# An order of its own for the last step of a fused attention kernel: all tiles of the last group transposed in one row, both output projections at the end

## The chip, the core and the metric

The kernel runs on one core of a Trainium2 chip. The metric is the time of one execution on the device, in microseconds. The reader needs five instruction streams of the core: TensorE (PE: matrix products, with PEld for its weight loads), VectorE (DVE), ScalarE (ACT), GpSimd (POOL) and SyncE (SP, which here issues transfers only). They run side by side and wait for each other through semaphores. TensorE writes its results to eight banks of PSUM; VectorE and ScalarE read them there.

## The reference, cut to what matters

Four residual layers in a row on x of shape (8, 128, 512): a linear layer with routed low-rank adapters, a gated MLP with low-rank adapters, a linear layer chosen per batch, and an attention layer. The change lies in the attention layer:

```
q = rope(rmsnorm(x @ Wq)); k = rope(rmsnorm(x @ Wk)); v = x @ Wv
k_all = concat(k_cache[block_table], k); v_all = concat(v_cache[block_table], v)
scores = q . k_all / sqrt(128)            # 32 query heads, 8 key heads, 640 keys
scores = where(valid, scores, -1e30)
o = softmax(scores) @ v_all               # (8, 128, 32 * 128)
x = x + o @ Wo
```

## The kernel before

The attention layer is cut into 32 steps (one batch and one pair of key heads each), and each step into two groups, one for each key head. A group has four query heads of 128 tokens and 640 keys, that is, five key tiles of 128. The 64 groups are numbered i; the last step holds groups 62 (even, s = 0) and 63 (odd, s = 1). Everything runs in single precision that is split in a high and a low part, so each product is three matrix products: high by high, low by high, high by low.

For a group the work goes like this, with the names of the code:

- `score` (TensorE, L1048 to L1050) makes the scores of one query head, six products of 320 columns, in PSUM banks 0 and 1 or 2 and 3 by turns. `mask_scores` (VectorE, L1924) adds the mask and finds the maximum. `exp_scores` (ScalarE, L1439) makes the exponentials and their sum. `invert_sum` (VectorE, L1929) inverts the sum and `scale_probs` (GpSimd, L648) scales the head's probabilities.
- `turn_probs` (TensorE, L1065) transposes one key tile of all four heads, four products with the identity, into bank 4 or 5. `high_probs` (ScalarE, L1445) copies the bank to `pt_h`, `low_probs` (VectorE, L1935) writes the rest to `pt_l`. There are two tiles of each.
- `weigh` (TensorE, L1080 to L1083) multiplies the turned tile with the values: two products with `pt_h`, one with `pt_l`, added up in bank 6 over the five tiles.
- `high_o` (ScalarE, L1517) and `low_o` (VectorE, L1940) split the group's output into `o_h` and `o_l`. `project_out` (TensorE, L761 to L763) multiplies it with the output weights, twelve products of 512 columns into bank 7, and `add_out` (VectorE, L1947) adds that bank to the accumulated output `acc`. SyncE stores a batch's part of `acc` once its last group is added (L555).

Nothing is scheduled by a program: the order on each engine is written out by hand in `half_even` and `half_odd`, once for TensorE, ScalarE, VectorE and GpSimd each. The scores of group i + 1 are made during group i, and the output projection of group i during group i + 1. In the last step there are no further queries and keys to make, so the branches for them fall away and the rest stays in the common order. GpSimd's order is not touched by the change.

Of the kernel before, what the change touches and what calls it, by code (L numbers as in the profile page):

```python
# [48 lines left out]
def build(nc, a, out, x3_dram, turn_dram, b_dram, bd_dram):  # L49
# [224 lines left out]
    with ExitStack() as ctx:  # L274
# [163 lines left out]
        def _(sp):  # L438
# [316 lines left out]
        def _(pe):  # L755
# [297 lines left out]
            def turn_probs(i, s, t):  # L1053
                if t == 1:
                    queries = min(i + 2, GROUPS) if isinstance(i, int) else i + 2
                    pe.wait_ge(q_low, queries)
                else:
                    wait(pe, pt_low, KT * i + t - (t > 0))
                    if is_step(i, 0) and t == 0:
                        pe.wait_ge(x3_low, NB)  # L1060
                c = key_tile(t) * P
                for h in range(REP):
                    if t == 0:
                        pe.wait_ge(prob_ready, 4 * i + h + 1)
                    mm = pe.transpose(ps[:, PT[t % 2], h * T:(h + 1) * T], prob[s][:, h, c:c + P], ident[:])  # L1065
                mm.then_inc(pt_full, 1)

            def weigh(i, m, par, s, t):

                if t == 0:  # L1070
                    wait(pe, o_taken, i)
                    pe.wait_ge(vn_low, m + 1)
                    vh, vl = vn_h[par][:, s], vn_l[par][:, s]
                else:
                    if t == 1:
                        pe.wait_ge(vc_low, i + 1)
                    vh, vl = v_h[s][:, key_tile(t)], v_l[s][:, key_tile(t)]
                x = (s + t) % 2
                pe.wait_ge(pt_high, KT * i + t + 1)
                pe.matmul(ps[:, OB], vh, pt_h[x][:], start=t == 0, stop=False)  # L1080
                pe.matmul(ps[:, OB], vl, pt_h[x][:], start=False, stop=False)  # L1081
                pe.wait_ge(pt_low, KT * i + t + 1)
                pe.matmul(ps[:, OB], vh, pt_l[x][:], start=False, stop=t == KT - 1).then_inc(pv_done, 1)  # L1083

            def project_out(i, s, new, *before):
# [5 lines left out]
                for semaphore, value in before:  # L1091
                    pe.wait_ge(semaphore, value)
                mm = split_products(ps[:, PJ], ([(o_h[:, h], o_l[:, h], w_h[u][:, h], w_l[u][:, h])
                                                 for h in range(REP)], True, True))
                mm.then_inc(out_projected, 1)

# [59 lines left out]
            def half_odd(i, n, par, scores, queries, out_rows, keys):  # L1156
# [26 lines left out]
                if keys:  # L1183
                    project_kv(*keys)

            def step(n, par, phase, k):
                last = not more(n, 1)
                i, m = 2 * n, n + 1
                first = isinstance(n, int) and n == 0
                if more(n, 1):  # L1190
# [13 lines left out]

            over_steps(pe, step)
            project_out(GROUPS - 1, 1, None, (out_added, GROUPS - 1))


        @block.scalar
        def _(act_e):  # L1210
# [231 lines left out]
            def high_probs(i, s, t):  # L1442
                act_e.wait_ge(pt_full, KT * i + t + 1)
                wait(act_e, pv_done, KT * i + t - 1)
                act_e.copy(pt_h[(s + t) % 2][:], ps[:, PT[t % 2]]).then_inc(pt_high, 1)  # L1445

# [67 lines left out]
            def high_o(i):  # L1514
                act_e.wait_ge(pv_done, KT * (i + 1))
                wait(act_e, out_projected, i)
                act_e.copy(o_h[:].rearrange("p h t -> p (h t)"), ps[:, OB]).then_inc(o_high, 1)  # L1517

# [35 lines left out]
            def half_odd(i, v, k, phase, blk, keys):  # L1554
# [39 lines left out]
            def step(n, par, phase, k):  # L1594
                last = not more(n, 1)
                m = n + 1
# [8 lines left out]
        def _(dve):  # L1605
# [325 lines left out]
            def low_probs(i, s, t):  # L1931
                dve.wait_ge(pt_high, KT * i + t + 1)
                wait(dve, pv_done, KT * i + t - 1)
                x = (s + t) % 2
                dve.tensor_tensor(pt_l[x][:], ps[:, PT[t % 2]], pt_h[x][:].bitcast(F32), ALU.subtract).then_inc(pt_low, 1)  # L1935

            def low_o(i):
                dve.wait_ge(o_high, i + 1)
                wait(dve, out_projected, i)
                dve.tensor_tensor(o_l[:].rearrange("p h t -> p (h t)"), ps[:, OB],  # L1940
                                  o_h[:].rearrange("p h t -> p (h t)").bitcast(F32), ALU.subtract).then_inc(o_taken, 1)
# [110 lines left out]
            def half_odd(i, scores, queries, out_rows, phase, blk, keys):  # L2052
# [36 lines left out]
                for u, c in splits(phase, 1)[3]:  # L2089
                    split_piece(u, c, blk)  # L2090

            def step(n, par, phase, k):
                last = not more(n, 1)
                i, m = 2 * n, n + 1
# [70 lines left out]
```

## Time and profile before

| what | value |
|---|---|
| median of 3 runs | 1380.13 us (1379.16 to 1380.27) |
| the profiled execution's own time | 1381.46 us |
| its span, first to last instruction | 1379.5 us |
| TensorE busy | 1357.7 us, 98% of the span |
| VectorE, ScalarE, GpSimd busy | 70%, 61%, 48% |
| mean granted TensorE clock | 0.997 |

The span is nearly filled by TensorE. The only slices of the span in which it is busy for less than nine tenths are the first and the last, each some 34 us long. The last step begins at 1346.3 us. All times below are microseconds from the start of the span.

### The profile page before, as it was taken

To read this page: it belongs to the slowest core of one execution; us is meant where nothing else is said; L and a number is where in the kernel's file an instruction comes from. 1 tells how busy PE (TensorE), PEld (TensorE's weight loads), DVE (VectorE), ACT (ScalarE), POOL (GpSimd) and SP (SyncE) were. 2 spreads that over 40 slices of the span, in tenths; PEclk is the share of its full clock that TensorE was granted. 3 is DMA by queue.
4 is the path that set the end of the run, shared out by engine and by line. 5 is a ranking of instruction groups with operands and counts; after the bars stand their busy time and mean duration, and the time that the engine had idled before them with its cause. 6 is when DMAs were issued, how large, how long until landed. Compare 5 with 4: busy or idle time off the path is not lost.

```text
span 1379.5 us, 27510 instructions
## 1 busy us (share of the span) xinstructions
PE 1357.7 (98%) x7600; PEld 1172.5 (85%) x7600; DVE 960.4 (70%) x2053; ACT 841.8 (61%) x2198; POOL 667.7 (48%) x857
## 2 busy tenths in 40 slices
PE   7999999999999999999999999999999999999997
PEld 7888899987888888888888888888888888888886
DVE  5754465678667678876667787766767877667774
ACT  3432244367666667776666677666666777666663
POOL 3010200046655556665555666555556666555552
PEclk9999999999999999999999999999999999999999
DMA  6446225443222224322222333222223342222210
GB/s 221 137 135 187 80 77 183 138 142 115 59 55 54 55 77 124 87 85 57 55 56 56 90 113 117 55 56 55 57 65 112 95 118 55 56 57 55 56 52 16
DMA packets 128626, 121.22 MB, mean 88 GB/s; under 512 B 86849, under 2 KB 108482, under 8 KB 125426
## 3 DMA queue, kind: packets, MB, share of 16 engines
q1 hardware_dynamic: 119338, 81.55, 21.3%
q0 software_dynamic: 7984, 33.73, 7.7%
q10 hardware_dynamic: 1152, 4.19, 0.7%
q8 instruction: 61, 1.00, 0.3%
q14 instruction: 91, 0.75, 0.2%
HBM read 111.01 MB, written 13.50 MB: 90 GB/s over the span
## 4 chain that ended last, share of the span: by engine, by line
PE 74%; DVE 1%; ACT 1%; issue 0%; ACTq 0%
PE ps L761 11%; PE ps L763 10%; PE ps L762 10%; PE ps L1065 10%; PE ps L1083 5%; PE ps L1080 5%; PE ps L1048 5%; PE ps L1049 5%; PE ps L1050 5%; PE ps L1081 5%; PE ps L1032 2%; PE ps L1019 0%; DVE w_l L1854 0%; ACT w_h L1381 0%; DVE o_l L1940 0%
## 5 line engine op out<-in xcount | busy, mean ns | idle before, releaser
L648 POOL TENSOR_SCALAR prob<-prob,rden 128x640 f32<-128x640 f32 x256 | 216.4, 851 | 209.0 <-DVE rden L1929 208.6
L1445 ACT CAST pt_h<-ps 128x512 fp32r<-128x512 f32 x320 | 184.8, 589 | 215.7 <-PE ps L1065 215.4
L1935 DVE TENSOR_TENSOR pt_l<-ps,pt_h 128x512 fp32r<-128x512 f32 x320 | 217.4, 688 | 120.0 <-ACT pt_h L1445 120.0
L1439 ACT ACTIVATE prob<-ps,negmax 128x640 f32<-128x640 f32 x256 | 206.1, 805 | 70.9 <-DVE negmax L1924 70.9
L1924 DVE CUSTOM_DVE_ANT_0 ps<-ps,mask,rs_q 128x640 f32<-128x640 f32 x256 | 226.0, 884 | 16.2 <-PE ps L1050 16.2
L1065 PE MATMUL ps<-ident,prob 128*128 128x128 f32 x1280 | 183.1, 273 | 1.1 <-POOL prob L648 1.0
L1065 PEld LDWEIGHTS ps<-ident,prob 128*128 128x128 f32 x1280 | 155.8, 141 | 28.4 <-POOL prob L648 2.2
L1048 PE MATMUL ps<-k_h,q_h 128*128 128x320 f32 x512 | 168.2, 329 | 2.5 <-ACT prob L1439 1.4
L761 PE MATMUL ps<-w_h,x_hl 128*128 128x512 f32 x384 | 159.1, 414 | 0.2 <-DVE w_l L1854 0.2
L1050 PE MATMUL ps<-k_h,q_l 128*128 128x320 f32 x512 | 158.2, 309 | 0.0
L1049 PE MATMUL ps<-k_l,q_h 128*128 128x320 f32 x512 | 158.0, 309 | 0.0
L763 PE MATMUL ps<-w_h,x_hl 128*128 128x512 f32 x384 | 150.9, 393 | 0.0
L762 PE MATMUL ps<-w_l,x_hl 128*128 128x512 f32 x384 | 149.9, 390 | 0.0
L643 POOL TENSOR_TENSOR part_s<-q_raw,turn 128x512 f32<-128x512 f32 x62 | 80.2, 1293 | 96.1 <-ACT q_raw L1412 96.1
L655 POOL TENSOR_TENSOR k_l<-kc,k_h 128x512 fp32r<-128x512 f32 x64 | 82.6, 1291 | 70.8 <-ACT k_h L1451 70.8
L761 PE MATMUL ps<-w_h,o_h 128*128 128x512 f32 x256 | 106.8, 417 | 3.5 <-DVE o_l L1940 1.9
L1080 PE MATMUL ps<-pt_h,v_h 128*128 128x512 f32 x256 | 106.5, 416 | 0.8 <-ACT pt_h L1445 0.8
L1083 PE MATMUL ps<-pt_l,v_h 128*128 128x512 f32 x256 | 102.5, 400 | 0.3 <-DVE pt_l L1935 0.3
L1048 PEld LDWEIGHTS ps<-k_h,q_h 128*128 128x128 f32 x512 | 96.4, 188 | 7.1 <-DVE q_l L1876 4.2
L1081 PE MATMUL ps<-pt_h,v_l 128*128 128x512 f32 x256 | 100.9, 394 | 0.0
L763 PE MATMUL ps<-w_h,o_l 128*128 128x512 f32 x256 | 100.7, 393 | 0.0
L762 PE MATMUL ps<-w_l,o_h 128*128 128x512 f32 x256 | 100.4, 392 | 0.0
(272 smaller groups left out, 3179.9 us busy)
## 6 DMA issues: line engine op xcount, KB each, us to landing
kc<-in_k_cache SPq DMA_DIRECT2D x512, 32.0 KB, 1.8
vc<-in_v_cache SPq DMA_DIRECT2D x512, 32.0 KB, 1.8
x_hl<-x_scratch POOLq DMA_DIRECT2D x30, 512.0 KB, 3.8
w_raw<-in_w SPq DMA_DIRECT2D x8, 1024.0 KB, 5.0
turn<-turn_scratch SPq DMA_DIRECT2D x31, 256.0 KB, 2.7
w_raw<-in_wq POOLq DMA_DIRECT2D x6, 1024.0 KB, 5.9
w_raw<-in_wo POOLq DMA_DIRECT2D x6, 1024.0 KB, 5.7
w_gu<-in_w_gu SPq DMA_DIRECT2D x11, 512.0 KB, 3.8
```

The lines of the kernel that those rows point to most:

```text
L648: pool.tensor_scalar(prob[s][:, h], prob[s][:, h], rden[:, s, h:h + 1], 1.0, ALU.mult, ALU.mult).then_inc(prob_ready, 1)
L761: pe.matmul(to, ah, bh, start=pairs[1] and n == 0, stop=False)
L762: pe.matmul(to, ah, bl, start=False, stop=False)
L763: mm = pe.matmul(to, al, bh, start=False, stop=pairs[2] and n == len(pairs[0]) - 1)
L1048: pe.matmul(to, q_h[s][:, h], k_h[s][:, cols], start=True, stop=False)
L1049: pe.matmul(to, q_h[s][:, h], k_l[s][:, cols], start=False, stop=False)
L1050: mm = pe.matmul(to, q_l[s][:, h], k_h[s][:, cols], start=False, stop=True)
L1065: mm = pe.transpose(ps[:, PT[t % 2], h * T:(h + 1) * T], prob[s][:, h, c:c + P], ident[:])
L1439: act_e.activation(prob[s][:, h], s_ps[:, h % 2, 0:KEYS], ACT.Exp, bias=negmax[:, s, h:h + 1], scale=-1.0, accum_out=den[:, s, h:h + 1]).t ...
L1445: act_e.copy(pt_h[(s + t) % 2][:], ps[:, PT[t % 2]]).then_inc(pt_high, 1)
L1924: dve.tensor_tensor_reduce(x, x, mask[par][:], rs_q[:, s, h:h + 1], 3.4e38, ALU.add, ALU.min, negmax[:, s, h:h + 1]).then_inc(masked, 1)
L1935: dve.tensor_tensor(pt_l[x][:], ps[:, PT[t % 2]], pt_h[x][:].bitcast(F32), ALU.subtract).then_inc(pt_low, 1)
```

## The change

The last step leaves `half_even` and `half_odd` and gets a function of its own, `last_step`, on TensorE, ScalarE and VectorE.

- The third and fourth score of group 63 come earlier: ahead of the third and the fourth transposed tile of group 62.
- The fourth score is masked on VectorE in front of the low part of the fourth tile of group 62, where it stood behind the split of that group's output. The second score is masked ahead of the addition of group 61's projection.
- The five tiles of group 63 are transposed in one row, into banks 5, 0, 1, 2 and 3 (the last four are the banks of the scores), and then weighed in one row. For the third of them the split halves go to the query tiles of group 62, `q_h[0]` and `q_l[0]`; the other four keep to the two `pt` pairs.
- The output projection of group 62 moves behind all that, and that of group 63 follows it in the same bank without a new start. Both are added with one `add_out`. Group 63's split output goes to `q_h[1]` and `q_l[1]`, so it need not wait for the projection of group 62 to release `o_h` and `o_l`.

```diff
+        def pt_bank(i, t):
+            return (PT[1], 0, 1, 2, 3)[t] if i == GROUPS - 1 else PT[t % 2]
...
+        def pt_tiles(i, s, t):
+            if i == GROUPS - 1 and t == 2:
+                return tuple(q[0][:].rearrange("p h t -> p (h t)") for q in (q_h, q_l))
+            x = (s + t + int(i == GROUPS - 1 and t > 2)) % 2
+            return pt_h[x][:], pt_l[x][:]
...
+        def out_tiles(i):
+            return (q_h[1], q_l[1]) if i == GROUPS - 1 else (o_h, o_l)
...
-                sp.wait_ge(out_added, HB * (STEPS - NB + b + 1))
+                sp.wait_ge(out_added, HB * (STEPS - NB + b + 1) - int(b == NB - 1))
...
-                else:
+                elif i < GROUPS - 1 or t == 0:
                     wait(pe, pt_low, KT * i + t - (t > 0))
...
+                mm = split_products(ps[:, PJ], ([(oh[:, h], ol[:, h], w_h[u][:, h], w_l[u][:, h])
+                                                 for h in range(REP)], i < GROUPS - 1, i != GROUPS - 2))
+                if i != GROUPS - 2:
+                    mm.then_inc(out_projected, 1)
...
+            def last_step(n, par):                      # TensorE
+                i = 2 * n
+                score(i + 1, n, par, 1, 0)
+                score(i + 1, n, par, 1, 1)
+                turn_probs(i, 0, 0)
+                turn_probs(i, 0, 1)
+                project_out(i - 1, 1, None, (q_roped, 2 * n + 2))
+                weigh(i, n, par, 0, 0)
+                score(i + 1, n, par, 1, 2)
+                turn_probs(i, 0, 2)
+                weigh(i, n, par, 0, 1)
+                score(i + 1, n, par, 1, 3)
+                turn_probs(i, 0, 3)
+                weigh(i, n, par, 0, 2)
+                turn_probs(i, 0, 4)
+                weigh(i, n, par, 0, 3)
+                weigh(i, n, par, 0, 4)
+                for t in range(KT):
+                    turn_probs(i + 1, 1, t)
+                for t in range(KT):
+                    weigh(i + 1, n, par, 1, t)
+                project_out(i, 0, None, (out_added, i))
+                project_out(i + 1, 1, None)
...
-            project_out(GROUPS - 1, 1, None, (out_added, GROUPS - 1))
...
-                wait(act_e, pv_done, KT * i + t - 1)
+                wait(act_e, pv_done, KT * i + t - (1 if i < GROUPS - 1 or t < 2 else 2))
...
+            def last_step(n, par):                      # ScalarE
+                i = 2 * n
+                high_probs(i, 0, 0)
+                high_probs(i, 0, 1)
+                high_v(n, par, 1)
+                exp_scores(i + 1, 1, 0)
+                exp_scores(i + 1, 1, 1)
+                for t in range(2, KT):
+                    high_probs(i, 0, t)
+                    if t < REP:
+                        exp_scores(i + 1, 1, t)
+                high_o(i)
+                for t in range(KT):
+                    high_probs(i + 1, 1, t)
+                high_o(i + 1)
...
-                dve.wait_ge(out_projected, i + 1)
-                wait(dve, out_added, i)
+                dve.wait_ge(out_projected, min(i + 1, GROUPS - 1))
+                wait(dve, out_added, min(i, GROUPS - 2))
```

VectorE, last step, group 62 from the third tile on. Before (`pt_l` is the low part of a tile, the two ISA rows are `mask_scores`):

```order
L1929 RECIPROCAL rden<-den 128x1 [waits exp_done]
L1935 TENSOR_TENSOR pt_l_112<-ps,pt_h_110 128x512 [waits pv_done,pt_high]
L1935 TENSOR_TENSOR pt_l_113<-ps,pt_h_111 128x512 [waits pv_done,pt_high]
L1929 RECIPROCAL rden<-den 128x1 [waits exp_done]
L1935 TENSOR_TENSOR pt_l_112<-ps,pt_h_110 128x512 [waits pv_done,pt_high]
L1924 ISA ps,negmax<-ps,mask_78,rs_q 128x640 [waits scored]
L1924 ISA negmax 128x1
L1940 TENSOR_TENSOR o_l<-ps,o_h 128x512 [waits out_projected,o_high]
L1924 ISA ps,negmax<-ps,mask_78,rs_q 128x640 [waits scored]
L1924 ISA negmax 128x1
L1929 RECIPROCAL rden<-den 128x1 [waits exp_done] x2
```

The same engine and place after the change:

```order
L1985 ISA ps,negmax<-ps,mask_78,rs_q 128x640 [waits scored]
L1985 ISA negmax 128x1
L1996 TENSOR_TENSOR pt_l_112<-ps,pt_h_110 128x512 [waits pv_done,pt_high]
L1990 RECIPROCAL rden<-den 128x1 [waits exp_done]
L1985 ISA ps,negmax<-ps,mask_78,rs_q 128x640 [waits scored]
L1985 ISA negmax 128x1
L1996 TENSOR_TENSOR pt_l_113<-ps,pt_h_111 128x512 [waits pv_done,pt_high]
L1990 RECIPROCAL rden<-den 128x1 [waits exp_done]
L1996 TENSOR_TENSOR pt_l_112<-ps,pt_h_110 128x512 [waits pv_done,pt_high]
L1990 RECIPROCAL rden<-den 128x1 [waits exp_done]
L2003 TENSOR_TENSOR o_l<-ps,o_h 128x512 [waits out_projected,o_high]
```

Both remaining masks moved ahead of the low parts that they followed, and the inversion of the fourth sum now stands behind the low part of the fifth tile.

TensorE, where the tiles of group 63 begin (`prob1`), before; the first three rows are the end of group 62's projection:

```order
6668 L761 MATMUL ps<-w_h4_72,o_h_100 128x512
6669 L762 MATMUL ps<-w_l4_74,o_h_100 128x512
6670 L763 MATMUL ps<-w_h4_72,o_l_101 128x512
6671 L1065 MATMUL ps<-ident_75,prob1_99 128x128 [waits prob_ready,pt_low]
6672 L1065 MATMUL ps<-ident_75,prob1_99 128x128 [waits prob_ready] x3
6673 L1065 MATMUL ps<-ident_75,prob1_99 128x128 [waits q_low]
6674 L1065 MATMUL ps<-ident_75,prob1_99 128x128 x3
6675 L1080 MATMUL ps<-pt_h1_111,vn_h1_126 128x512 [waits pt_high,vn_low,o_taken]
6676 L1081 MATMUL ps<-pt_h1_111,vn_l1_127 128x512
6677 L1083 MATMUL ps<-pt_l1_113,vn_h1_126 128x512 [waits pt_low]
6678 L1065 MATMUL ps<-ident_75,prob1_99 128x128 [waits pt_low]
6679 L1065 MATMUL ps<-ident_75,prob1_99 128x128 x3
```

The same place after the change:

```order
6656 L1095 MATMUL ps<-pt_h0_110,v_h0_132 128x512 [waits pt_high]
6657 L1096 MATMUL ps<-pt_h0_110,v_l0_134 128x512
6658 L1098 MATMUL ps<-pt_l0_112,v_h0_132 128x512 [waits pt_low]
6659 L1080 MATMUL ps<-ident_75,prob1_99 128x128 [waits prob_ready,pt_low]
6660 L1080 MATMUL ps<-ident_75,prob1_99 128x128 [waits prob_ready] x3
6661 L1080 MATMUL ps<-ident_75,prob1_99 128x128 [waits q_low]
6662 L1080 MATMUL ps<-ident_75,prob1_99 128x128 x15
6663 L1095 MATMUL ps<-pt_h1_111,vn_h1_126 128x512 [waits pt_high,vn_low,o_taken]
6664 L1096 MATMUL ps<-pt_h1_111,vn_l1_127 128x512
6665 L1098 MATMUL ps<-pt_l1_113,vn_h1_126 128x512 [waits pt_low]
6666 L1095 MATMUL ps<-pt_h0_110,v_h1_133 128x512 [waits pt_high,vc_low]
```

The twenty transposes now follow the weighed fifth tile of group 62 directly, and no projection stands between them.

TensorE at the end of the program, before:

```order
6693 L1080 MATMUL ps<-pt_h1_111,v_h1_133 128x512 [waits pt_high]
6694 L1081 MATMUL ps<-pt_h1_111,v_l1_102 128x512
6695 L1083 MATMUL ps<-pt_l1_113,v_h1_133 128x512 [waits pt_low]
6696 L761 MATMUL ps<-w_h0_60,o_h_100 128x512 [waits out_added,o_taken]
6697 L762 MATMUL ps<-w_l0_62,o_h_100 128x512
```

After, from the last weighed tile on:

```order
6675 L1095 MATMUL ps<-pt_h0_110,v_h1_133 128x512 [waits pt_high]
6676 L1096 MATMUL ps<-pt_h0_110,v_l1_102 128x512
6677 L1098 MATMUL ps<-pt_l0_112,v_h1_133 128x512 [waits pt_low]
6678 L776 MATMUL ps<-w_h4_72,o_h_100 128x512 [waits out_added,o_taken]
6679 L777 MATMUL ps<-w_l4_74,o_h_100 128x512
```

The row behind the last weighed tile was the projection of group 63 (weights `w_h0`) and is now that of group 62 (weights `w_h4`), whose split output is older; the twelve products of group 63 follow it.

## Rows read from the trace of the kernel before

**Rows 1.** The page's chain that ended last, by engine, shares of the span.

```profile
PE 74%; DVE 1%; ACT 1%; issue 0%; ACTq 0%
```

**Rows 2.** Windows: start:end, length, busy (count) per engine, clock, DMA share, GB/s.

```profile
1352.49:1376.40 23.91, 20.83 (x96) 15.23 (x94) 10.48 (x23) 8.14 (x17) 3.21 (x4) 0.93 0.03 11
```

**Rows 3.** Timeline of TensorE: start, us, engine, line, operation, count [idle before <-releaser].

```profile
1346.88 0.30 PE L1048 MATMUL ps<-k_h,q_h 128*128 128x320 f32 x1
...
1347.75 0.31 PE L1048 MATMUL ps<-k_h,q_h 128*128 128x320 f32 x1
...
1352.25 0.40 PE L1083 MATMUL ps<-pt_l,vn_h 128*128 128x512 f32 x1
...
1352.49 0.60 PE L1065 MATMUL ps<-ident,prob 128*128 128x128 f32 x4
...
1352.84 0.48 PE L1080 MATMUL ps<-pt_h,v_h 128*128 128x512 f32 x1
```

**Rows 4.** Timeline of TensorE: the four long waits of the last step.

```profile
1355.00 0.50 PE L1080 MATMUL ps<-pt_h,v_h 128*128 128x512 f32 x1 [0.77 <-ACT pt_h L1445]
...
1360.32 0.51 PE L761 MATMUL ps<-w_h,o_h 128*128 128x512 f32 x1 [0.53 <-DVE o_l L1940]
...
1364.53 0.47 PE L1080 MATMUL ps<-pt_h,vn_h 128*128 128x512 f32 x1 [0.33 <-ACT pt_h L1445]
...
1371.75 0.59 PE L761 MATMUL ps<-w_h,o_h 128*128 128x512 f32 x1 [1.40 <-DVE o_l L1940]
```

**Rows 5.** Timeline of the end of the program.

```profile
1369.85 0.50 PE L1083 MATMUL ps<-pt_l,v_h 128*128 128x512 f32 x1
1370.38 0.59 ACT L1517 CAST o_h<-ps 128x512 fp32r<-128x512 f32 x1 [1.32 <-PE ps L1083]
1371.00 0.69 DVE L1940 TENSOR_TENSOR o_l<-ps,o_h 128x512 fp32r<-128x512 f32 x1 [1.21 <-ACT o_h L1517]
...
1375.50 0.39 PE L761 MATMUL ps<-w_h,o_h 128*128 128x512 f32 x1
...
1375.95 0.40 PE L763 MATMUL ps<-w_h,o_l 128*128 128x512 f32 x1
1376.39 0.69 DVE L1947 TENSOR_TENSOR acc<-ps,acc 128x512 f32<-128x512 f32 x1 [4.69 <-PE ps L763]
```

**Rows 6.** Timeline of VectorE, ScalarE and GpSimd around two masked scores.

```profile
1351.63 0.80 ACT L1439 ACTIVATE prob<-ps,negmax 128x640 f32<-128x640 f32 x1 [1.20 <-DVE negmax L1924]
...
1352.32 0.19 ACT L1439 ACTIVATION_READ_ACCUMULATOR prob<-ps,negmax 128x1 f32 x1
...
1352.61 0.88 DVE L1924 CUSTOM_DVE_ANT_0 ps<-ps,mask,rs_q 128x640 f32<-128x640 f32 x1
...
1353.41 0.16 DVE L1929 RECIPROCAL rden<-den 128x1 f32<-128x1 f32 x1
1353.58 0.80 ACT L1439 ACTIVATE prob<-ps,negmax 128x640 f32<-128x640 f32 x1 [1.07 <-DVE negmax L1924]
...
1353.68 0.80 POOL L648 TENSOR_SCALAR prob<-prob,rden 128x640 f32<-128x640 f32 x1 [1.88 <-DVE rden L1929]
...
1354.37 1.06 ACT L1445 CAST pt_h<-ps 128x512 fp32r<-128x512 f32 x2
1354.98 1.29 DVE L1935 TENSOR_TENSOR pt_l<-ps,pt_h 128x512 fp32r<-128x512 f32 x2 [1.41 <-ACT pt_h L1445]
```

**Rows 7.** Windows, columns as in the second group: clock is the third number from the right.

```profile
292.10:295.50 3.40, 2.63 (x18) 1.94 (x16) 3.35 (x7) 3.22 (x13) 3.23 (x4) 1.00 0.17 40
...
1368.30:1371.70 3.40, 2.05 (x8) 0.84 (x6) 1.67 (x3) 1.17 (x2) 0.00 (x0) 1.00 0.00 0
1371.70:1375.10 3.40, 3.35 (x8) 2.60 (x9) 0.00 (x0) 0.00 (x0) 0.00 (x0) 0.55 0.00 0
```

**Rows 8.** Timeline of TensorE: a row of transposes in an earlier stretch.

```profile
292.82 0.60 PE L948 MATMUL ps<-ident,acc 128*128 128x128 f32 x4
```

More of the change, by code:

```diff
@@ L1064, in turn_probs @@
                         pe.wait_ge(prob_ready, 4 * i + h + 1)
-                    mm = pe.transpose(ps[:, PT[t % 2], h * T:(h + 1) * T], prob[s][:, h, c:c + P], ident[:])
+                    mm = pe.transpose(ps[:, pt_bank(i, t), h * T:(h + 1) * T], prob[s][:, h, c:c + P], ident[:])
                 mm.then_inc(pt_full, 1)
@@ L1077, in weigh @@
                     vh, vl = v_h[s][:, key_tile(t)], v_l[s][:, key_tile(t)]
-                x = (s + t) % 2
+                high, low = pt_tiles(i, s, t)
                 pe.wait_ge(pt_high, KT * i + t + 1)
-                pe.matmul(ps[:, OB], vh, pt_h[x][:], start=t == 0, stop=False)
-                pe.matmul(ps[:, OB], vl, pt_h[x][:], start=False, stop=False)
+                pe.matmul(ps[:, OB], vh, high, start=t == 0, stop=False)
+                pe.matmul(ps[:, OB], vl, high, start=False, stop=False)
                 pe.wait_ge(pt_low, KT * i + t + 1)
-                pe.matmul(ps[:, OB], vh, pt_l[x][:], start=False, stop=t == KT - 1).then_inc(pv_done, 1)
+                pe.matmul(ps[:, OB], vh, low, start=False, stop=t == KT - 1).then_inc(pv_done, 1)
             def project_out(i, s, new, *before):
@@ L1188, in step @@
                 i, m = 2 * n, n + 1
-                first = isinstance(n, int) and n == 0
+                if last:
+                    return last_step(n, par)
+                first = n == 0
                 if more(n, 1):
@@ L1443, in high_probs @@
                 act_e.wait_ge(pt_full, KT * i + t + 1)
[L1444 to L1445 removed]
+                wait(act_e, pv_done, KT * i + t - (1 if i < GROUPS - 1 or t < 2 else 2))
+                act_e.copy(pt_tiles(i, s, t)[0], ps[:, pt_bank(i, t)]).then_inc(pt_high, 1)
             def high_k(m, par, s):
@@ L1515, in high_o @@
                 act_e.wait_ge(pv_done, KT * (i + 1))
-                wait(act_e, out_projected, i)
-                act_e.copy(o_h[:].rearrange("p h t -> p (h t)"), ps[:, OB]).then_inc(o_high, 1)
+                if i < GROUPS - 1:
+                    wait(act_e, out_projected, i)
+                act_e.copy(out_tiles(i)[0][:].rearrange("p h t -> p (h t)"), ps[:, OB]).then_inc(o_high, 1)
             def half_even(i, v, k, phase, blk):
@@ L1592, in half_odd @@
                     square_k(keys[0])
+            def last_step(n, par):
[13 more added lines that the diff above has]
+                high_o(i + 1)
             def step(n, par, phase, k):
+                if not more(n, 1):
+                    return last_step(n, par)
                 last = not more(n, 1)
@@ L2090, in half_odd, with last_step @@
                     split_piece(u, c, blk)
+            def last_step(n, par):
+                i, scores = 2 * n, (2 * n + 1, n, par, 1)
+                low_probs(i, 0, 0)
+                low_probs(i, 0, 1)
+                mask_scores(*scores, 0)
+                mask_scores(*scores, 1)
+                add_out(i - 1, (n - 1) % NB)
+                invert_sum(i + 1, 1, 0)
+                mask_scores(*scores, 2)
+                low_probs(i, 0, 2)
+                invert_sum(i + 1, 1, 1)
+                mask_scores(*scores, 3)
+                low_probs(i, 0, 3)
+                invert_sum(i + 1, 1, 2)
+                low_probs(i, 0, 4)
+                invert_sum(i + 1, 1, 3)
+                low_o(i)
+                for t in range(KT):
+                    low_probs(i + 1, 1, t)
+                low_o(i + 1)
             def step(n, par, phase, k):
+                if not more(n, 1):
+                    return last_step(n, par)
                 last = not more(n, 1)
```

18 lines of the change are left out of this document (9 added, 9 removed).

## The prediction, made before the changed kernel ran

> **What bounds the kernel now.** First comes the page's chain that ended last: 74% of the span is on TensorE and 1% each on VectorE and ScalarE [rows 1], so time is won only where TensorE stands still or runs slowly. The reader is to see next how much of that lies in the stretch that the change reorders. From 1352.49, where the first weighed tile of group 62 is issued, to 1376.40, where TensorE ends, the window is 23.9 us long at a mean clock of 0.93 [rows 2]. The next views are the timeline's waits in it and the clock's windows.
>
> The work of that stretch, at full clock: a score is six products and takes 1347.75 - 1346.88 = 0.87 us. A transposed tile takes 1352.84 - 1352.49 = 0.35 us [rows 3]. A product of 512 columns takes (1375.95 - 1375.50) / 2 = 0.226 us [rows 5], so a weighed tile (three) takes 0.68 and a projection (twelve) 2.71. The stretch holds 2 scores, 8 transposed tiles, 9 weighed tiles and 2 projections: 1.74 + 2.80 + 6.12 + 5.42 = 16.1 us. It lasts to the last product's start plus one cadence, 1375.95 + 0.23 = 1376.18, so 23.7 us. Some 7.6 us are waits, restarts and slow clock. The largest are these. The four long waits are 0.77, 0.53, 0.33 and 1.40 [rows 4]. These idle times count from modelled ends; by starts, the last one is 1371.75 - (1369.85 + 0.23) = 1.67. The clock falls behind it, to 0.55 in the window from 1371.70 [rows 7]. From 1371.75 to 1375.50 [rows 4, 5] there are nine starts, 3.75 us where full clock gives 9 x 0.226 = 2.03, so the low level costs 1.7 us.
>
> **The change, part by part.** The work of TensorE stays the same; the sum is a walk down its new order, with the moments at which the other engines hand over. The rules for them: a mask frees VectorE after 0.80 us, and its exponential starts 0.97 after it. An exponential frees ScalarE after 0.79, and its sum is ready after 0.88. GpSimd scales a head in 0.80 and starts 0.27 after the inversion began. A high part frees ScalarE after 0.48 and its low part starts 0.61 after it, frees VectorE after 0.60 and is ready after 0.69 [rows 6]. From a tile's first transpose to its high part I take 0.64, the 0.60 of the row [rows 3] and a handover of 0.04 (1370.38 against 1369.85 + 0.50 [rows 5]).
>
> *Scores ahead of the tiles.* The third score needs the first one's exponentials: 1351.63 + 0.88 = 1352.51 [rows 6], so TensorE waits 0.07 and starts at 1352.56. Then it is score to 1353.43, third tile to 1353.78, weighed tile to 1354.46, score to 1355.33, fourth tile to 1355.69, weighed tile to 1356.37, fifth tile to 1356.72. VectorE masks the third score at about 1353.63 and the fourth at 1355.54. ScalarE makes the third high part at 1354.07 and the third exponential at 1354.60, the fourth pair at 1355.98 and 1356.51. No weighed tile up to here waits: the 0.77 of before goes. What is late next is the fourth tile's low part, behind the fourth mask: it starts at 1356.60 and is ready at 1357.29, so the third product of that weighed tile waits 0.18. The fifth high part waits for the fourth exponential and starts at 1357.30. TensorE waits 0.36 for it (to 1357.94, by the 0.64 from high part to product) and 0.28 for its low part, and is through at 1359.0 with a restart.
>
> *Five tiles in a row.* The fourth sum is ready at 1357.40, but its inversion stands behind the low part of the fifth tile (1357.92 to 1358.52). So it starts at 1358.52. GpSimd scales from 1358.79 to 1359.59, and TensorE, after the transposes of three heads, waits some 0.34 for the fourth head of the first tile. Before, the same chain lay beside the projection of group 62; that cover is gone. The 17 transposes left take 1.7 us (the row's 0.35 is 0.09 each; single starts inside it are (0.60 - 0.27) / 3 = 0.11 apart, 0.27 being one transpose), to 1361.3. Beside them ScalarE and VectorE split group 62's output (1359.2 to 1360.5) and then the tiles: lows ready at 1361.3, 1361.9 and 1362.5; the fourth, whose buffer waits for the first weighed tile, at about 1363.5, the fifth at 1364.2. TensorE wants them at 1361.7, 1362.4, 1363.1, 1363.8 and 1364.5. None is late, by 0.3 us at the least. The five weighed tiles end at 1364.7.
>
> *Both projections at the end.* The first needs nothing young. The split of group 63's output (0.62 + 0.69 by [rows 5]) starts at 1364.9 and ends at 1366.2, under the first projection, which runs to 1367.4. So the handover of 1.67 us costs nothing, and it would be the bound only if the split took twice as long. The second projection ends at 1370.1. One addition and one store follow as before; the addition fewer lies off the path. SyncE's queue holds only the waiting store, which starts on the single addition. The new tiles, banks and semaphore counts cost nothing: same shapes, same engines.
>
> *Sum.* Work 16.1, waits 0.07 + 0.18 + 0.36 + 0.28 + 0.34 = 1.2, restarts and slower transposes 0.3, together 17.6 us against 23.7. Gain 6.1 us, at full clock. Low end of my own waits, none at all: gain 7.3. High end, twice as long: gain 4.9. Against the execution it is read from this gives 1381.46 - 6.1 = 1375.4. That execution is 1.3 us above the median of the timed runs. The fall of the clock at its end costs 1.7 and needs TensorE to have been idle at the wrong moment, so the timed runs may lack it: then the gain against 1380.13 is 4.4, giving 1375.7. If they have it, 1374.0. I take 1375.4.
>
> **The clock among the transposes.** The clock's two levels are 1.2 and 2.4 GHz. In the 3.4 us before it fell at the end TensorE had issued 8 products and then waited for the split; from 292.10 to 295.50 it issued 18, and the clock stayed at 1.00 [rows 7]. Of these, 14 were transposes, in four rows of the timeline, the first at 292.82 [rows 8]. The new order has a thinner stretch than that: from 1357.6 to 1361.3 TensorE issues 3 weighing products, 20 transposes and about 1 us of nothing. "TensorE: Matmul & The Clock Gate" of the Trainium skill says in its Part 4 that the full clock level does not engage for transposes. By that rule the new order falls to the low level in or behind this stretch (rival 1). The trace of before has no such long row of transposes and leaves it open.
>
> **Rivals.**
> 1. The clock falls at about 1361, among or behind the transposes, and comes back as it did at the end of before. Price as read there, 1.7 us: gain 4.4, time 1377.1. For it: the stretch is thin. Against: 14 transposes at 1.00 [rows 7, 8]. It depends on the moment, so not each run need show it. Chance 0.25.
> 2. A handover becomes the bound. The inversion behind the fifth low part, and the two buffers for tiles four and five, each have slack of 0.3 us or less. With two of them late by 0.7 the gain is 4.7, time 1376.8. Chance 0.08.
> 3. The end isn't TensorE's: stores or another queue set it and nothing moves, 1380.1. Against: the addition starts 0.04 after the last product's end [rows 5]. Chance 0.03.
> 4. Slower: the clock falls at 1361 and stays low to the end, since the weighed tiles begin with waits. 15 + 24 products at 0.417 (3.75 / 9) instead of 0.226 cost 7.4 us, less the gain of 6.1: 1381.46 + 1.3 = 1382.8, and with my own waits twice as long 1384.0. It decides from some 32 slow products on. Against: behind 1371.70 the level was back after nine starts [rows 4, 5, 7]. Chance 0.02.
> 5. The change doesn't do what it says: an order held back by a wait on one semaphore. The tiles of group 63 keep only waits that are long fulfilled. With rival 3.
>
> **How the numbers follow.** Forecast 0.62, with its own range 1374.0 to 1376.6. The 8 in 10 must take in 1377.1 of rival 1, with 0.4 for a run basis without the old fall: 1373.7 to 1377.5. Below 1373.7 would need no wait at all. This kernel's measurement can tell 0.2%, that is 2.8 us, from no change. Within it (1377.4 to 1382.9) lie rival 3, and the part of rival 1 in which the old runs had no fall and the new ones do (1380.13 - 4.4 + 1.7 = 1377.4, half above): 0.10. Faster 0.88, slower 0.02.
>
> **What would show it.** In the profile after, TensorE's last product should start at about 1370 and the addition at 1370.4; no wait above 0.5 us should stand between the last weighed tile and the end; the third product of the fourth and both halves of the fifth weighed tile of group 62 should wait; the first tile of group 63 should wait for GpSimd by some 0.3 us. Windows from 1361 to 1365 at 1.00 speak for the forecast, one near 0.5 for rival 1. The prediction is wrong if the two projections are not back to back, or if the clock falls for the whole tail.

## The result and the profile after

| what | before | after |
|---|---|---|
| median (range, runs) | 1379.58 us (1379.16 to 1380.27, 9) | 1375.87 us (1375.19 to 1376.56, 9) |
| ratio, 95% interval | | 0.997 (0.9961 to 0.9978) |
| profiled execution, its span | 1381.46, 1379.5 us | 1376.56, 1374.6 us |
| first score of the last step starts | 1346.34 | 1346.95 |
| last product starts | 1375.95 | 1371.06 |
| from the one to the other | 29.6 us | 24.1 us |

The kernel is faster by 3.7 us, 0.3%. The forecast was 1375.4, its range 1373.7 to 1377.5. The last row of the table is the measure used from here on, the *tail*: it holds everything that the change touches. Where the last step starts differs from profile to profile, between 1345.26 and 1346.95 in the thirteen profiles of this study, with no relation to the edits, which all come later. So two profiles are compared by their tails, not by their spans.

TensorE's timeline of the kernel after around the early scores, with the row that answers to the first of [rows 4], the weighed third tile, at 1356.52:

```profile
1353.18 0.41 PE L1063 MATMUL ps<-k_h,q_h 128*128 128x320 f32 x1
...
1354.16 0.60 PE L1080 MATMUL ps<-ident,prob 128*128 128x128 f32 x4
...
1354.51 0.48 PE L1095 MATMUL ps<-pt_h,v_h 128*128 128x512 f32 x1
1354.83 0.39 PE L1096 MATMUL ps<-pt_h,v_l 128*128 128x512 f32 x1
...
1355.30 0.30 PE L1063 MATMUL ps<-k_h,q_h 128*128 128x320 f32 x1
...
1356.17 0.60 PE L1080 MATMUL ps<-ident,prob 128*128 128x128 f32 x4
1356.52 0.48 PE L1095 MATMUL ps<-pt_h,v_h 128*128 128x512 f32 x1
...
1357.65 0.47 PE L1095 MATMUL ps<-pt_h,v_h 128*128 128x512 f32 x1
1357.97 0.39 PE L1096 MATMUL ps<-pt_h,v_l 128*128 128x512 f32 x1
1358.19 0.48 PE L1098 MATMUL ps<-pt_l,v_h 128*128 128x512 f32 x1
1358.77 0.50 PE L1095 MATMUL ps<-pt_h,v_h 128*128 128x512 f32 x1
1359.10 0.39 PE L1096 MATMUL ps<-pt_h,v_l 128*128 128x512 f32 x1
1359.50 0.50 PE L1098 MATMUL ps<-pt_l,v_h 128*128 128x512 f32 x1
```

No row here carries a bracketed wait any more: the weighed third tile starts 0.35 us behind its transposes, the length of a transposed tile. What is left shows in the starts. The fifth weighed tile starts at 1358.77 where 1358.19 + 0.23 = 1358.42 was possible, so it waits 0.35, and its last product comes 0.40 after the one before it, 0.17 late.

The row of transposes and the chain to the fourth head, VectorE and GpSimd included:

```profile
1359.36 0.15 DVE L1990 RECIPROCAL rden<-den 128x1 f32<-128x1 f32 x1
...
1359.61 0.80 POOL L663 TENSOR_SCALAR prob<-prob,rden 128x640 f32<-128x640 f32 x1 [0.52 <-DVE rden L1990]
1359.83 2.70 PE L1080 MATMUL ps<-ident,prob 128*128 128x128 f32 x20
...
1362.29 0.48 PE L1095 MATMUL ps<-pt_h,vn_h 128*128 128x512 f32 x1
```

GpSimd is through at 1360.41, 0.58 behind the start of the row, and the row fills 2.46 us up to the next product.

The end, which answers to [rows 5]:

```profile
1365.84 0.39 PE L776 MATMUL ps<-w_h,o_h 128*128 128x512 f32 x1
1366.04 0.59 ACT L1560 CAST q_h<-ps 128x512 fp32r<-128x512 f32 x1 [1.43 <-PE ps L1098]
...
1366.66 0.69 DVE L2003 TENSOR_TENSOR q_l<-ps,q_h 128x512 fp32r<-128x512 f32 x1 [1.33 <-ACT q_h L1560]
...
1368.57 0.39 PE L776 MATMUL ps<-w_h,q_h 128*128 128x512 f32 x1
...
1371.06 0.39 PE L778 MATMUL ps<-w_h,q_l 128*128 128x512 f32 x1
1371.49 0.69 DVE L2010 TENSOR_TENSOR acc<-ps,acc 128x512 f32<-128x512 f32 x1 [4.14 <-PE ps L778]
```

The split of group 63's output runs from 1366.04 to 1367.35 under the projection of group 62, and the second projection takes over at 1368.57 without a gap. From 1365.84 to 1371.06 there are 23 steps from start to start, 0.227 us each. The clock, in windows that answer to [rows 7]:

```profile
1346.95:1371.30 24.35, 24.11 (x130) 19.85 (x130) 13.27 (x27) 12.20 (x31) 7.96 (x10) 1.00 0.03 11
1358.00:1361.40 3.40, 3.16 (x18) 1.95 (x17) 1.64 (x5) 1.88 (x6) 1.60 (x2) 1.00 0.00 0
1361.40:1364.80 3.40, 3.40 (x22) 2.96 (x21) 2.74 (x5) 2.16 (x5) 0.00 (x0) 1.00 0.00 0
```

It stays at its upper level, 2.4 GHz, through the whole last step.

### The profile page after: what moved, and what is told of

The parts are those of the page before. It is cut to its first block, busy times and chain, and to the rows that moved or that the text cites. A ratio compares the mean times of both kernels' runs of the same rounds, so it can differ in the third digit from the quotient of the medians.

```text
span 1374.6 us, 27505 instructions
## 1 busy us (share of the span) xinstructions
PE 1354.9 (99%) x7600; PEld 1171.5 (85%) x7600; DVE 959.2 (70%) x2052; ACT 840.7 (61%) x2198; POOL 666.2 (48%) x857
## 4 chain that ended last, share of the span: by engine, by line
PE 74%; DVE 1%; ACT 1%; issue 0%; POOLq 0%; POOL 0%
PE ps L776 11%; PE ps L778 10%; PE ps L777 10%; PE ps L1080 10%; PE ps L1098 5%; PE ps L1063 5%; PE ps L1065 5%; PE ps L1064 5%; PE ps L1095 5%; PE ps L1096 5%; PE ps L1047 2%; PE ps L1034 0%; DVE w_l L1915 0%; ACT w_h L1423 0%; DVE ps L1985 0%
## 5 line engine op out<-in xcount | busy, mean ns | idle before, releaser
L1064 PEld LDWEIGHTS ps<-k_l,q_h 128*128 128x128 f32 x512 | 96.6, 189 | 2.4
```

What stands on the lines that cost most here:

```text
L1064: pe.matmul(to, q_h[s][:, h], k_l[s][:, cols], start=False, stop=False)
```

## The experiments

Each is an edit of one of the two kernels. *Tail* is the measure above, taken from the profile of that run. The diffs show TensorE's part, where the other engines follow it, and leave out buffers and counts that only go along.

### Is the fall of the clock part of the time before?

The kernel before, unchanged.

> The kernel before, run again, so that each run shows its mean clock. The profiled execution had two stretches at the low level (mean clock 0.997), one near 313 us and one in the last projection; the kernel after had one (0.999). Theory 1, the fall at the end depends on the moment: most timed runs show 0.999 or 1.000, those with 0.997 are some 1.7 us longer, median about 1379.6. Theory 2, it belongs to the order of the work: nearly all runs show 0.997 or 0.998, and it is part of the 1379.6.

Measured: 1379.81 us (11 runs); ten runs have a mean clock of 1.000, one 0.999. Of the 32 runs of the kernel before that stood beside this kernel and the next three, 20 show 1.000 (mean 1379.47 us), 5 show 0.999, 4 show 0.998 and 3 show 0.997 (mean 1381.19). The profile of this run has the waits of [rows 4], but no fall in the last step, and a tail of 28.0 us. TensorE's timeline of it behind the long wait, and the windows before and behind that point:

```profile
1372.16 0.50 PE L761 MATMUL ps<-w_h,o_h 128*128 128x512 f32 x1 [1.40 <-DVE o_l L1940]
...
1374.32 0.39 PE L761 MATMUL ps<-w_h,o_h 128*128 128x512 f32 x1
```

```profile
1368.70:1372.10 3.40, 2.06 (x8) 0.85 (x6) 1.67 (x3) 1.17 (x2) 0.00 (x0) 1.00 0.00 0
1372.10:1375.50 3.40, 3.00 (x12) 2.17 (x12) 0.31 (x2) 0.00 (x0) 0.00 (x0) 1.00 0.00 0
```

TensorE had done the same ahead of the wait as in [rows 7], eight products and then 1.40 us of nothing, and here the clock did not fall. So the order of the work does not decide by itself whether the clock falls, as theory 1 has it; what does is not shown. The fall costs 1.6 us in the tail (29.6 against 28.0): the nine steps from 1371.75 to 1375.50 took 3.75 us, and here the same nine, from 1372.16 to 1374.32, take 2.16. In the time the three runs at 0.997 are 1.7 us longer than those at 1.000 (1381.19 against 1379.47). The profile that the prediction was read from, at 0.997, had a second fall near 313 us, and runs at 0.999 average 1379.71, so 1.5 us of that would belong to the fall at the end, if the other runs had theirs where the profiles do. It is one of the few executions that had the fall at the end. At full clock the change takes 28.0 - 24.1 = 3.9 us from the tail.

### One half at a time

The first half alone keeps the early scores and masks and puts the rest back as it was before:

```diff
                 weigh(i, n, par, 0, 4)
-                for t in range(KT):
-                    turn_probs(i + 1, 1, t)
-                for t in range(KT):
-                    weigh(i + 1, n, par, 1, t)
-                project_out(i, 0, None, (out_added, i))
-                project_out(i + 1, 1, None)
+                project_out(i, 0, None, (out_added, i))
+                turn_probs(i + 1, 1, 0)
+                turn_probs(i + 1, 1, 1)
+                for t in range(KT):
+                    weigh(i + 1, n, par, 1, t)
+                    if t + 2 < KT:
+                        turn_probs(i + 1, 1, t + 2)
+                project_out(i + 1, 1, None, (out_added, i + 1))
```

> Only the first half of the change: scores and masks of group 62 early, but the projection of group 62 before the tiles of group 63, which are turned and weighed by twos as before. Measure: from the first score of the last step to the start of the last product (before 29.6 us, of it 1.7 from the low clock; after 24.1). Theory (the halves need each other): TensorE waits about 1.6 us for the split of group 62's output, which the last score covered in part, and the end is as before: 28.3 us at full clock, 30.0 with the fall; time within 1 us of before. Rival (the early scores are worth something alone): 26 to 27 us, 1377.5 to 1378.5.

Measured: 1381.95 us (1379.91 to 1383.59, 10 runs), ratio to before 1.0015 (1.0006 to 1.0024); tail 31.7 us. TensorE's timeline of this kernel behind the weighed fifth tile, and windows around the two falls in its last step:

```profile
1359.70 0.67 PE L774 MATMUL ps<-w_h,o_h 128*128 128x512 f32 x1 [1.40 <-DVE o_l L2003]
...
1363.45 0.39 PE L774 MATMUL ps<-w_h,o_h 128*128 128x512 f32 x1
```

```profile
1356.00:1359.90 3.90, 2.40 (x9) 1.10 (x8) 1.94 (x5) 1.61 (x4) 1.60 (x2) 1.00 0.00 0
1359.90:1363.30 3.40, 3.40 (x9) 2.63 (x9) 0.00 (x0) 0.00 (x0) 0.00 (x0) 0.50 0.00 0
...
1373.50:1376.90 3.40, 3.40 (x9) 2.63 (x8) 0.00 (x0) 0.00 (x0) 0.00 (x0) 0.50 0.00 0
```

The wait stands where it was expected, in front of the projection of group 62, which no score covers any longer. The clock fell twice. The nine steps behind the first wait take 3.75 us (1359.70 to 1363.45), 1.6 more than at full clock, and the last projection runs from 1372.74 to 1376.95, 4.21 us where the kernel before at full clock needs 2.61, again 1.6. So the tail without the falls is 31.7 - 3.2 = 28.5, where 28.3 was expected. The early scores alone gain nothing, and they add a second place where the clock can fall.

The second half alone has group 62 in the order of before on all three engines:

```diff
                 weigh(i, n, par, 0, 0)
-                score(i + 1, n, par, 1, 2)
                 turn_probs(i, 0, 2)
                 weigh(i, n, par, 0, 1)
-                score(i + 1, n, par, 1, 3)
                 turn_probs(i, 0, 3)
                 weigh(i, n, par, 0, 2)
                 turn_probs(i, 0, 4)
+                score(i + 1, n, par, 1, 2)
                 weigh(i, n, par, 0, 3)
                 weigh(i, n, par, 0, 4)
+                score(i + 1, n, par, 1, 3)
                 for t in range(KT):
                     turn_probs(i + 1, 1, t)
```

> Only the second half of the change: group 62 in the order of before, then the five tiles of group 63 in one row and both projections at the end. Theory: behind the fourth score TensorE waits for mask, exponential, inversion and scaling, some 3.5 us, with no projection over it; then row, weighing and projections run without a wait. First score to last product 27.3 us at full clock, 29.0 if the clock falls behind the wait: against before at full clock (27.9) a gain of 0.6 us only, or a loss of 1. Rival (the end is what matters, the early scores are not needed): 24.5 us, time within 0.5 us of the kernel after.

Measured: 1380.32 us (1379.24 to 1382.78, 10 runs), ratio 1.0005 (0.9996 to 1.0015); tail 29.1 us with one fall in it. TensorE's timeline and windows of this kernel:

```profile
1359.69 0.38 PE L1080 MATMUL ps<-ident,prob 128*128 128x128 f32 x2
...
1362.15 0.33 PE L1080 MATMUL ps<-ident,prob 128*128 128x128 f32 x1 [2.08 <-POOL prob L663]
...
1363.24 3.20 PE L1080 MATMUL ps<-ident,prob 128*128 128x128 f32 x17 [0.76 <-POOL prob L663]
```

```profile
1360.60:1364.00 3.40, 1.08 (x8) 0.90 (x9) 0.76 (x4) 1.27 (x3) 1.59 (x2) 1.00 0.00 0
1364.00:1367.40 3.40, 3.40 (x16) 3.21 (x14) 1.89 (x3) 1.27 (x3) 0.00 (x0) 0.50 0.00 0
```

The row of transposes starts at 1359.69 with two heads and gets its fourth at 1363.24, 3.5 us later, as the theory has it: mask, exponential, inversion and scaling lie in between. None of the ten runs has a mean clock above 0.999. The fall in the profile costs 1.7 us: the 17 transposes from 1363.24 take 2.86 us to the next product and the three products behind them 1.39, where at full clock 17 transposes take 1.77 (in the last version below) and the three products 0.78 (in the kernel after). At full clock the first half is worth 28.0 - 28.5 = -0.5 us and the second 28.0 - 27.4 = 0.6 us. Both together are worth 3.9. Each half opens a wait that the other closes: the projection which the second half moves away had covered the chain behind the late scores, and the early scores make that cover needless.

### The cover of the last handover

```diff
+                project_out(i, 0, None, (out_added, i))
                 for t in range(KT):
                     weigh(i + 1, n, par, 1, t)
-                project_out(i, 0, None, (out_added, i))
                 project_out(i + 1, 1, None)
```

> The kernel after with one move: the projection of group 62 stands between the turned row and the weighing, so nothing covers the split of group 63's output at the end. Theory (the cover of the last handover is worth its full length): a wait of 1.6 to 1.7 us appears in front of the last projection, first score to last product 25.7 us, time up by 1.6 us against the kernel after. Rival (the clock falls behind that wait, as in the profile of before): another 1.7 us, 27.4 us, time up by 3.3.

Measured: tail 25.8 us, 1.7 more than after; median 1376.42 us (9 runs). TensorE's row in front of the last projection:

```profile
1369.45 0.50 PE L776 MATMUL ps<-w_h,q_h 128*128 128x512 f32 x1 [1.40 <-DVE q_l L2003]
```

The wait is back with the length of before. No fall followed in the profile, and seven of the nine runs show a mean clock of 1.000, so the rival missed. The time rose by less than the tail: 0.6 us by the medians, 1.2 us between the runs at 1.000 (1376.78 against 1375.62). What makes up the rest isn't settled: the start of the last step varies by as much from profile to profile, and the chip alone does not explain it, since at 1.000 the kernel before took 1379.47 us on the chip of this run and 1379.46 on the one where the kernel after was run again.

### The places without slack

The fourth score masked behind the low part of the fourth tile, that is, this part of the change undone:

```diff
-                mask_scores(*scores, 3)
                 low_probs(i, 0, 3)
+                mask_scores(*scores, 3)
                 invert_sum(i + 1, 1, 2)
```

> The kernel after with one part undone: the fourth score masked behind the low part of group 62's fourth tile. Theory (mask, exponential, high part of the fifth tile and scaling hang on it in a chain without slack): the mask starts at 1358.02 instead of 1356.37, so everything behind it moves by 1.65 us: first score to last product 25.8 us, time up by 1.6. Rival (there is slack, since the low part starts when it did): up by less than 0.5.

Measured: tail 25.8 us; 1378.77 us (1376.84 to 1379.87, 10 runs). The timeline of VectorE, ScalarE and TensorE in this kernel:

```profile
1356.05 0.69 DVE L1996 TENSOR_TENSOR pt_l<-ps,pt_h 128x512 fp32r<-128x512 f32 x1 [1.25 <-ACT pt_h L1487]
...
1356.66 0.88 DVE L1985 CUSTOM_DVE_ANT_0 ps<-ps,mask,rs_q 128x640 f32<-128x640 f32 x1
...
1357.64 0.79 ACT L1481 ACTIVATE prob<-ps,negmax 128x640 f32<-128x640 f32 x1 [1.62 <-DVE negmax L1985]
...
1358.42 0.57 ACT L1487 CAST pt_h<-ps 128x512 fp32r<-128x512 f32 x1
...
1359.05 0.50 PE L1095 MATMUL ps<-pt_h,v_h 128*128 128x512 f32 x1 [1.75 <-ACT pt_h L1487]
```

VectorE stands idle for 1.25 us in front of the low part, with the mask queued behind it. The late mask delays the exponential, and in ScalarE's order the fifth tile's high part stands behind that. The chain is as tight as expected, 1.7 us in the tail. The time rises by 2.9 us. Three of ten runs show a clock of 1.000 (mean 1377.48), the other seven 0.998 or 0.999 (mean 1379.1), so the rest would fit a fall of the clock behind the long wait in most runs. That is not shown: the one profile has no fall.

The inversion of the fourth sum in front of the fifth low part:

```diff
-                low_probs(i, 0, 4)
                 invert_sum(i + 1, 1, 3)
+                low_probs(i, 0, 4)
                 low_o(i)
```

> The kernel after with one swap on VectorE: the inversion of the fourth sum in front of the low part of group 62's fifth tile. Theory: in the kernel after, the fourth head's probabilities are ready at 1360.41, 0.58 us after TensorE begins the row of transposes at 1359.83; the inversion can start at 1358.25 instead of 1359.36, so they are ready by 1359.9 and the row starts without a wait: first score to last product 23.7 us instead of 24.1, time down by 0.4 us. Rival (the row is bound by its own pace or by the copies behind it): no change.

Measured: tail 23.8 us; 1375.74 us (7 runs). TensorE's row of transposes in this kernel:

```profile
1359.32 2.35 PE L1080 MATMUL ps<-ident,prob 128*128 128x128 f32 x20
1361.42 0.48 PE L1095 MATMUL ps<-pt_h,vn_h 128*128 128x512 f32 x1
```

The row takes 2.10 us in place of 2.46, so the wait for the fourth head was 0.36 us. That is in the tail; the medians differ by 0.1 us, which these runs can't tell from nothing. Beside the kernel before on its own chip this version is 4.35 us faster (1380.09 - 1375.74), where the kernel after is 4.0 faster on another.

Without the third pair of buffers:

```diff
-            if i == GROUPS - 1 and t == 2:
-                return tuple(q[0][:].rearrange("p h t -> p (h t)") for q in (q_h, q_l))
-            x = (s + t + int(i == GROUPS - 1 and t > 2)) % 2
+            x = (s + t) % 2
...
-                wait(act_e, pv_done, KT * i + t - (1 if i < GROUPS - 1 or t < 2 else 2))
+                wait(act_e, pv_done, KT * i + t - 1)
```

> The kernel after without the third pair of buffers: the third tile of group 63 uses the same two pairs as the others, so its high part waits until the first tile has been weighed. Theory (the prediction held the new buffers to leave 0.3 us of slack, so without them the weighing waits): the low part of the third tile is ready 0.45 us late and that of the fifth 0.25 more, together with restarts 0.7 to 0.9 us: first score to last product 24.9 us. Rival (two pairs are enough, since the row of transposes runs ahead): no change, 24.1 us.

Measured: tail 25.3 us, 1.15 more than after; 1376.93 us (10 runs) beside 1375.80 for the kernel after on the same chip. TensorE's timeline of the weighing of group 63:

```profile
1362.12 0.40 PE L1096 MATMUL ps<-pt_l,v_h 128*128 128x512 f32 x1
1362.55 0.50 PE L1093 MATMUL ps<-pt_h,v_h 128*128 128x512 f32 x1
1362.89 0.40 PE L1094 MATMUL ps<-pt_h,v_l 128*128 128x512 f32 x1
1363.28 0.50 PE L1096 MATMUL ps<-pt_l,v_h 128*128 128x512 f32 x1
```

The third weighed tile waits for its high part and for its low part (0.43 and 0.39 us between starts in place of 0.23), with 0.34 instead of 0.23 to the next start behind each, 0.58 us in all, and the fifth does so again. Twice 0.58 is the 1.15. The expectation had left out the wait for the high part. So the third pair of buffers is a needed part of the row.

### Do transposes hold the clock?

```diff
-                for h in range(REP):
+                for h in [h for _ in range(4 if i == GROUPS - 1 else 1) for h in range(REP)]:
                     if t == 0:
                         pe.wait_ge(prob_ready, 4 * i + h + 1)
```

> The kernel after with each transpose of group 63 issued four times in a row into the same place, 80 in place of 20; the output stays what it was. Some 6 us of nothing but transposes. Theory 1 (the granted clock falls on transposes alone, the rule of the Trainium skill's page on TensorE): a window at the low level (near 0.5) in or right behind the row, and the time up by more than the 60 transposes cost. Theory 2 (transposes hold the clock): 1.00 from 1358 to 1372; 60 more at 0.09 to 0.11 us each, time up by 5.4 to 6.6 us.

Measured: 1382.68 us (8 runs); tail 30.6 us, 6.5 more than after, 0.109 us for each of the 60 transposes. The time is 2.6 us above that of the kernel before on the same chip; the kernel after, on another, is 4.0 below it, so it rose by 6.6. Timeline and windows of this kernel:

```profile
1359.46 9.25 PE L1080 MATMUL ps<-ident,prob 128*128 128x128 f32 x80
1368.47 0.47 PE L1095 MATMUL ps<-pt_h,vn_h 128*128 128x512 f32 x1
```

```profile
1359.46:1362.90 3.44, 3.31 (x30) 3.06 (x29) 1.21 (x2) 1.17 (x2) 0.57 (x1) 1.00 0.00 0
1362.90:1366.30 3.40, 3.40 (x34) 3.40 (x33) 1.29 (x3) 1.17 (x2) 0.00 (x0) 1.00 0.00 0
1366.30:1369.70 3.40, 3.40 (x28) 3.19 (x26) 0.27 (x1) 0.20 (x1) 0.00 (x0) 1.00 0.00 0
```

Nine microseconds of nothing but transposes leave the granted clock at 1.00, so theory 2 holds. The eight runs show a mean clock of 0.999 or 1.000. The Trainium skill's "TensorE: Matmul & The Clock Gate" (Part 4) says that the full level does not engage for transposes, and that was the case for rival 1. Here the measurement decides against it, for a clock that is up when the row begins and a row without long waits; in the second half alone, where waits of 2.08 and 0.76 us came first, the clock did fall within the row. Whether transposes raise a low clock was not tried.

### A version that beats both

Two inversions one place earlier, and the first three heads of group 63's first tile transposed where TensorE waited:

```diff
                 weigh(i, n, par, 0, 3)
+                turn_probs(i + 1, 1, 0, (0, 1, 2))
                 weigh(i, n, par, 0, 4)
-                for t in range(KT):
+                turn_probs(i + 1, 1, 0, (3,))
+                for t in range(1, KT):
                     turn_probs(i + 1, 1, t)
...
-                low_probs(i, 0, 3)
                 invert_sum(i + 1, 1, 2)
-                low_probs(i, 0, 4)
+                low_probs(i, 0, 3)
                 invert_sum(i + 1, 1, 3)
+                low_probs(i, 0, 4)
```

> The kernel after with three moves: the inversions of the third and fourth sum each one place earlier on VectorE, and the first three heads of group 63's first tile transposed in front of the weighed fifth tile of group 62, where TensorE waits. Theory: of the waits left in the kernel after (0.35 in front of that weighed tile, 0.17 in it, 0.4 for the fourth head) some 0.7 us go: first score to last product 23.4 us, time down by 0.7 against the kernel after. Rival (the copies of group 62's fifth tile, not TensorE's order, set the pace): down by no more than the swap of the inversion alone, 0.4.

Measured: tail 23.45 us; 1375.02 us (1374.60 to 1375.52, 5 runs), ratio to before 0.9964 (0.9951 to 0.9978). TensorE's timeline of this kernel:

```profile
1357.71 0.48 PE L1102 MATMUL ps<-pt_l,v_h 128*128 128x512 f32 x1
...
1358.03 0.49 PE L1083 MATMUL ps<-ident,prob 128*128 128x128 f32 x3
...
1358.29 0.50 PE L1099 MATMUL ps<-pt_h,v_h 128*128 128x512 f32 x1
```

The three transposes fill the gap in front of the weighed fifth tile. The kernel after and this one were then run on one chip:

> The kernel after, run again on one chip with the two below and with the kernel before. Theory (what the profiles show, 28.0 us at full clock before against 24.1 after from the first score of the last step to the last product, is the whole gain): about 3.9 us less than before among runs of mean clock 1.000, median 1375.7. Rival (something outside the last step moved too): a gain under 3 or over 5 us.

> The version with the first three heads of group 63's first tile ahead of the weighed fifth tile and both inversions earlier, now beside the kernel after on the same chip. Theory: 0.66 us less than the kernel after, as its profile says (23.45 against 24.11 us). Rival (the difference was between chips): within 0.2 us of it.

| kernel, same chip | median us (runs) | mean us of the runs at clock 1.000 | tail us |
|---|---|---|---|
| before | 1379.80 (18) | 1379.46 (9) | |
| after | 1375.80 (8) | 1375.70 (5) | 24.1 |
| this version | 1375.05 (5) | 1374.60 (3) | 23.4 |

The kernel after is 4.0 us faster than before by the medians and 3.8 at full clock, against 3.9 in the tails. This version gives 0.75 us on top, where 0.66 was expected.

## Why the prediction came out as it did

The median, 1375.87, lies 0.5 us above the forecast, and one term of the sum, restarts and slower transposes, was too small by 0.8. The waits came to 1.0 us where the sum had 1.2.

- **Which waits go, and what is late next.** The profile after starts the last step 0.61 us later. With that added, the walk meets the trace at the third score, 1353.17 forecast and 1353.18 measured, and then falls short by two or three tenths: fourth weighed tile 1357.33 and 1357.65, fifth 1358.55 and 1358.77, row of transposes 1359.6 and 1359.83. The fifth weighed tile waits 0.35 us in front (0.36 forecast) and 0.17 inside (0.28). The fourth head costs 0.36 us, shown by the swapped inversion (0.34). The wait of 0.18 inside the fourth weighed tile did not come, since TensorE reached it later.
- **The missed term, restarts and slower transposes.** The sum had 0.3 us for both. In the profile after, a product behind transposes takes 0.32 us to the next start, not 0.23 (1354.51 to 1354.83, 1357.65 to 1357.97), and the row of 20 takes 2.10 us without its wait, where the sum counted 5 x 0.35 = 1.75. The stretch of the sum begins where the first weighed tile is through (1352.49 before; the prediction says that the tile is issued there) and lasts 1371.29 - 1353.10 = 18.2 us in the kernel after, 17.6 forecast. The waits in it are 0.08 + 0.35 + 0.17 + 0.36 = 1.0 (1.2 forecast), so the rest is 17.2: 16.1 of work and 1.1 for restarts and slower transposes, where the sum had 0.3. The gain between the two profiles is 29.6 - 24.1 = 5.5 us, not 6.1. The prediction calls its 6.1 a gain at full clock, but it holds the fall of before; at full clock the gain is 3.9 us, not 6.1 - 1.7 = 4.4.
- **The basis.** The prediction saw that the fall of the clock might be missing from the timed runs, and that the gain against their median would then be 4.4. It took 1375.4, the profiled execution less the whole 6.1. In that step the fall stands on both sides and drops out: with the 5.5 measured it gives 1376.0, 0.1 from the median, so nearly all of the miss is the term above. The other way, 1380.13 - 4.4 = 1375.7, comes nearer by luck: its gain is 0.5 too large, and its median of three runs is 0.5 above the 1379.58 of nine. Only 3 of 32 runs of before show the mean clock of that profile, so most runs gain about 3.9 us and not 5.5.
- **The handover under the first projection.** Shown: the split ends at 1367.35, 1.2 us before it is needed (1.2 forecast), and without the cover the tail is 1.7 us longer. The buffers had little slack, as said: without the third pair 1.15 us are lost.
- **Rival 1, the clock falls among the transposes.** Neither profile of the kernel after shows a fall in the last step, and four times the transposes don't bring one. All 17 runs have a mean clock of 0.999 or 1.000. Both profiles are at 0.999 and have their fall near 313 us (0.55 in the window from 313.60); where it lay in the other four runs at 0.999 is not known. **Rival 2, a handover as the bound,** did not happen, but the undone mask and the missing buffers show how near it was. **Rivals 3 and 5** fall with the profile: the addition starts 0.04 us after the last product's end, and the order is as written. **Rival 4** needed a fall that did not come.

## What to carry to other kernels

Two parts of a reordering can each close the wait that the other opens: here the halves are worth -0.5 and 0.6 us and the whole 3.9, so ask of each moved block what it had been covering. A stretch at the low clock in one profile is worth subtracting only if the mean clock of the timed runs shows it too. A change near the end of a long program is best measured from a fixed point close to it, as the part ahead varied by 1.7 us among profiles, nearly half the effect.

## What the runs showed of the hardware that was not expected

- The same eight products and the same wait of 1.40 us were followed by the low clock in one profile (0.55) and by the full clock in another (1.00). With a wait of 2.08 us and another of 0.76 us soon after it, none of ten runs had a mean clock of 1.000; with one of 1.75 us three of ten had; with the 1.40 of the kernel before 54 of 84; of the kernel after, which has none of these, 11 of 17. A mean clock does not say where the fall lay.
- Eighty transposes in a row, 9.0 us, left the clock at 1.00. In rows of 17, 20 and 80, with the wait for the fourth head taken out, each takes 0.104 to 0.109 us.
- Behind the first product after transposes the next one starts 0.09 us later than in a stream of products.
